# 16-head attention on eight cores: the second sequence prepared beside the first, value weighting before transposed scores, zero multiplications in even steps

## The edit

Period 0 no longer prepares sequence 1: its input moments, normalization, transposition, projections, rotation and splitting now follow those of sequence 0 in periods -2 and -1, and its projections go to banks 2 and 3 of `quad`. Copies of the key rows are issued in another order, and the two loads of the output projection of the second block move from the end of period 0 to behind the placing of the maxima of sequence 0. On TensorE, `weigh` stands before `score_t` in its step. Before `score_t` in steps 2, 4 and 6 of periods 1 to 3, TensorE waits for the maxima of the last chunk and multiplies zeros six times into bank 3 of `quad`; the zero multiplications of periods 0 and 1 get other counts. On VectorE `normalize` stands before `row_max`. The moved bodies of VectorE and ScalarE become functions with unchanged contents (`projected`, `rotate_swapped`, `rotate_straight`, `input_moments`, `keep_xT`, `high_part`).

```diff
--- before.py
+++ after.py
@@ -317,6 +317,9 @@
         def period(p):
             if live(p - 1):
                 place_max(p - 1)
+            if p == 1:
+                load_out(sp, t, window, 0)
+                load_out(sp, t, window, 1)
             if p == -1:
                 place_key_rows(0)
             if live(p + 1):
@@ -326,15 +329,13 @@
                 place_low(p + 1, 0)
                 place_high(p + 1, 1)
                 place_low(p + 1, 1)
-            if p in (-1, 0):
-                place_key_rows(p + 2)
             if p == -1:
+                place_key_rows(1)
+            if p == 0:
                 load_projections(sp, t, window, 0)
                 for name in ("scales", "rope", "head_sum", "mask_q"):
                     sp.dma_start(window[name][:], t["b_" + name]).then_inc(window["sems"]["const_in"], 16)
-            if p == 0:
-                load_out(sp, t, window, 0)
-                load_out(sp, t, window, 1)
+                place_key_rows(2)
 
         for p in PERIODS:
             period(p)
@@ -390,24 +391,29 @@
                 s, i = pair_at(p, k)
                 if live(s):
                     mask(s, i)
-                if k == 3 and live(p + 1) and p >= 0:
+                if k == 3 and live(p + 1) and p > 0:
                     add_rotated(p + 1)
-                if k == 4 and live(p + 1) and p >= 0:
+                if k == 4 and live(p + 1) and p > 0:
                     low_part(p + 1)
+                if (p, k) == (-1, 0):
+                    pool.wait_ge(rstd_set, 2)
+                    pool.wait_ge(xT_mm, 1)
+                    norm_apply(1, xn[:], mean_var, rstd, xn_centred, xn_set)
+                if (p, k) == (-1, 5):
+                    add_rotated(1)
+                    low_part(1)
+                    clear_slots(2)
+                    clear_v(1)
                 if k == 1 and live(p - 3):
                     pool.wait_ge(rstd2_set, count(p - 3, 1))
                     norm_apply(p - 3, z[:, rows(p - 3), :], mean_var2, rstd2, z_centred, z_set)
                 if k == 6 and p == -2:
                     clear_v(0)
                     clear_slots(1)
-                if k == 6 and live(p + 2) and p > -2:
+                if k == 6 and live(p + 2) and p >= 0:
                     pool.wait_ge(rstd_set, count(p + 2, 1))
-                    if live(p + 1):
-                        pool.wait_ge(xT_mm, count(p + 1, 1))
+                    pool.wait_ge(xT_mm, count(p + 1, 1))
                     norm_apply(p + 2, xn[:], mean_var, rstd, xn_centred, xn_set)
-                    if p == -1:
-                        clear_slots(2)
-                        clear_v(1)
                 if (p, k) == (1, 0):
                     pool.wait_ge(window["sems"]["w_hi"], 1)
                     pool_low_weights(nc, window, "w_qk")
@@ -420,15 +426,15 @@
             period(p)
 
     def tensor(pe, fill):
-        def keep_busy(n):
+        def keep_busy(n, bank=bank_o):
 
             for _ in range(n):
-                nc.tensor.matmul(bank_o[:, 0:T], m["idle"][:, 0:128], m["idle"][:], start=True, stop=True,
+                nc.tensor.matmul(bank[:, 0:T], m["idle"][:, 0:128], m["idle"][:], start=True, stop=True,
                                  skip_group_check=True)
 
         def work_bank(s, n):
 
-            return quad[:, n, :] if s == 0 else bank_7
+            return quad[:, 2 * s + n, :] if s < 2 else bank_7
 
         pe.wait_ge(idle_set, 1)
         keep_busy(26)
@@ -439,6 +445,8 @@
             pe.wait_ge(xn_set, count(s, 1))
             if live(s - 2):
                 pe.wait_ge(max_lo_set, count(s - 2, 1))
+            elif s == 1:
+                pe.wait_ge(xT_set, 1)
             for i in range(TILES):
                 last = nc.tensor.transpose(bank_7[:, i * 128:(i + 1) * 128], xn[:, i, :], ident[:])
             last.then_inc(xT_mm, 1)
@@ -451,14 +459,16 @@
             last.then_inc(swap_mm, 1)
 
         def project_qk(s):
-            if s > 0:
+            if s > 1:
                 pe.wait_ge(rot_s_set, count(s, 1))
             for i in range(2):
                 last = nc.tensor.matmul(work_bank(s, 1)[:, i * T:(i + 1) * T], w_qk[:, i, :], xT[s % 2][:], start=True, stop=True)
             last.then_inc(qk_mm, 1)
 
         def project_v(s):
-            if live(s + 1):
+            if s == 0:
+                pe.wait_ge(xT_set, 2)
+            elif live(s + 1):
                 pe.wait_ge(rot_c_set, count(s + 1, 1))
             else:
                 pe.wait_ge(window["sems"]["state_set"], 2)
@@ -483,7 +493,7 @@
             if s > 0 or c > 0:
                 pe.wait_ge(max_set, 2 * count(s, CHUNKS, c - 1))
             else:
-                pe.wait_ge(rot_c_set, 1)
+                pe.wait_ge(rot_c_set, 2)
             for j in range(4):
                 diag = quad[:, j, :].rearrange("p (a n) -> p a n", n=128)[:, 0:4:3, :]
                 nc.tensor.matmul(diag, identb[:], mask_q[:], start=True, stop=False, skip_group_check=True)
@@ -558,18 +568,27 @@
                 if (p, k) == (-1, 0):
                     pe.wait_ge(w_qk_in, 16)
                 if (p, k) == (0, 0):
-                    keep_busy(40)
+                    keep_busy(28)
                     pe.wait_ge(const_in, 16 * N_CONST)
+                if live(p - 2) and k in (1, 3, 5):
+                    weigh(p - 2, (k + 1) // 2)
+                if k == 7 and live(p - 1):
+                    weigh(p - 1, 0)
                 s, i = pair_at(p, k)
+                if live(s) and live(p) and k in (2, 4, 6):
+                    pe.wait_ge(max_set, 2 * count(p, CHUNKS, k // 2 - 1))
+                    keep_busy(6, quad[:, 3, :])
                 if live(s):
                     score_t(s, i)
                 if k == 0 and live(p - 1):
                     transpose_max(p - 1)
                 if k % 2 == 0 and live(p):
                     score(p, k // 2)
-                if live(p - 2) and k in (1, 3, 5):
-                    weigh(p - 2, (k + 1) // 2)
-                if live(p + 1):
+                if (p, k) == (-1, 4):
+                    transpose_x(1)
+                    project_swapped(1)
+                    project_qk(1)
+                if live(p + 1) and p != 0:
                     if k == 1:
                         transpose_x(p + 1)
                     if k == 2:
@@ -580,10 +599,8 @@
                     project_v(p)
                 if k == 7 and live(p - 2):
                     project_out(p - 2)
-                if k == 7 and live(p - 1):
-                    weigh(p - 1, 0)
-                if p == 0 or (p, k) == (1, 0):
-                    keep_busy((8, 6, 4, 4, 6, 6, 8, 8)[k])
+                if p == 0 or p == 1 and k < 3:
+                    keep_busy(8)
                 fill(p, k)
 
         for p in PERIODS:
@@ -618,6 +635,28 @@
                     dve.wait_ge(mT_mm, count(s - 2, 1))
             for i, cols in enumerate((slice(0, 128), slice(T, 2 * T))):
                 nc.vector.tensor_reduce(row_maxs[s % 2][:, i, c:HA:4], quad[:, :, cols], AX.X, ALU.max).then_inc(max_set, 1)
+
+        def projected(s, n):
+            return (quad[:, 2 * s + n, :] if s < 2 else bank_7[:]).rearrange("p (a t) -> p a t", a=2)
+
+        def rotate_swapped(s):
+            dve.wait_ge(swap_mm, count(s, 1))
+            if live(s - 1):
+                dve.wait_ge(qk_set, count(s - 1, 1))
+            else:
+                dve.wait_ge(rope_in["rope_s"], 16)
+            nc.vector.tensor_tensor(rot_s[:], projected(s, 0), rope_s[:], ALU.mult).then_inc(rot_s_set, 1)
+
+        def rotate_straight(s):
+            dve.wait_ge(qk_mm, count(s, 1))
+            if s == 0:
+                dve.wait_ge(rope_in["rope_c"], 16)
+            nc.vector.tensor_tensor(rot_c[:], projected(s, 1), rope_c[:], ALU.mult).then_inc(rot_c_set, 1)
+
+        def input_moments(s):
+            dve.wait_ge(x_in[s], 16)
+            norm_sums(s, stats, stats_set, mv_set)
+            norm_moments(s, stats, mean_var, stats_set, mv_set, xn_set)
 
         def low_max(s):
 
@@ -675,46 +714,33 @@
                     dve.wait_ge(xa_set, count(p - 3, 1))
                     norm_sums(p - 3, stats2, stats2_set, mv2_set)
                     norm_moments(p - 3, stats2, mean_var2, stats2_set, mv2_set, z_set)
+                if live(p - 2) and k in (2, 6):
+                    normalize(p - 2, k // 4)
                 if live(p) and k % 2 == 0:
                     row_max(p, k // 2)
                 if live(p - 2):
                     if k == 1:
                         align_den(p - 2, 0)
-                    if k == 2:
-                        normalize(p - 2, 0)
                     if k == 5:
                         align_den(p - 2, 1)
-                    if k == 6:
-                        normalize(p - 2, 1)
                     if k == 7:
                         dve.wait_ge(out_mm, count(p - 2, 1))
```

(64 more changed lines are left out.)

## The program it belongs to

```python
def _layernorm(x, axis=-1, eps=1e-05):
    m = jnp.mean(x, axis=axis, keepdims=True)
    v = jnp.var(x, axis=axis, keepdims=True)
    return (x - m) / jnp.sqrt(v + eps)

# _L0_attn_ref: D_MODEL = 128, NUM_HEADS = 16, HEAD_DIM = 8
qkv = jnp.einsum('bti,oi->bto', x, W_qkv)
qkv = qkv.reshape(Bsz, Tlen, 3 * NUM_HEADS, HEAD_DIM).transpose(0, 2, 1, 3)
q, k, v = jnp.split(qkv, 3, axis=1)
q = _apply_rope(q, cos_sin)
k = _apply_rope(k, cos_sin)
scores = jnp.einsum('bhqd,bhkd->bhqk', q, k) / np.sqrt(HEAD_DIM).astype(np.float32)
scores = jnp.where(causal[None, None], scores, -jnp.inf)
attn = jax.nn.softmax(scores, axis=-1)
o = jnp.einsum('bhqk,bhkd->bhqd', attn, v)
o = o.transpose(0, 2, 1, 3).reshape(Bsz, Tlen, D_MODEL)
return jnp.einsum('bti,oi->bto', o, W_out)

# the whole
x = x + _L0_attn_ref(_layernorm(x, axis=-1), L0_attn_W_qkv, L0_attn_W_out)
x = x + _L0_ffn_ref(_layernorm(x, axis=-1), L0_ffn_wqkv, ...)
```

## Where the time went without the edit

| what | value |
|---|---|
| time, median of 3 runs | 343.09 us (340.19 to 345.01) |
| the profiled execution, its own time | 346.41 us |
| its span, slowest core (core 0) | 344.7 us |
| spans of the other cores | 333.4 to 337.8 us |
| mean granted TensorE clock, core 0 / others | 0.871 / 0.893 to 0.913 |
| TensorE busy, share of the span | 86% |
| VectorE / ScalarE / GpSimd busy | 60% / 56% / 39% |
| share of the chain that ended last: TensorE | 48% |
| issue / VectorE / GpSimd / ScalarE / DMA | 17% / 10% / 9% / 8% / 4% |

### Its profile

How to read it: one execution, slowest core, us unless ns; L and a number is a source line. 1 busy time by engine, 2 the same in 40 slices (tenths; PEclk the granted TensorE clock), 3 DMA queues, 4 the chain that set the end, 5 groups by cost and what they waited for, 6 DMA issues and landing times.

```text
span 344.7 us, 7880 instructions; the slowest of 8 cores (333.4 to 344.7 us)
## 1 busy us (share of the span) xinstructions
PE 296.9 (86%) x3068; PEld 220.3 (64%) x3068; DVE 207.8 (60%) x402; ACT 191.5 (56%) x427; POOL 136.0 (39%) x171
## 2 busy tenths in 40 slices
PE   7789678967879888797999989999999999888754
PEld 5666345644546646666778768788687787666652
DVE  4356586325324636666958977968688589475412
ACT  2103163414426465483797794877868967846452
POOL 4318082514213727444537444543345334410000
PEclk9989896556555589899999999999999999999975
DMA  6564240120000041223020030020110200200001
GB/s 145 135 178 95 68 91 10 33 60 6 0 2 4 2 109 45 50 69 84 2 63 0 2 65 2 2 64 0 37 29 3 63 0 2 64 17 2 16 0 30
DMA packets 13829, 14.20 MB, mean 41 GB/s; under 512 B 2272, under 2 KB 11744, under 8 KB 13792
## 3 DMA queue, kind: packets, MB, share of 16 engines
q1 hardware_dynamic: 13792, 13.70, 16.3%
HBM read 5.56 MB, written 0.52 MB: 18 GB/s over the span
## 4 chain that ended last, share of the span: by engine, by line
PE 48%; issue 17%; DVE 10%; POOL 9%; ACT 8%; DMA 4%; SPq 3%; POOLq 0%; DVEq 0%; ACTq 0%
PE bank L526 5%; PE bank L426 4%; POOL b_heads L902 3%; PE quad L1077 3%; PE bank L1182 3%; ACT probs L751 3%; PE bank L1136 3%; PE pair L509 2%; PE quad L489 2%; DMA b_rep<-b_rn 2%; POOL b_heads L916 2%; PE quad L1087 2%; DVE b_heads L620 2%; ACT b_p L1476 2%; PE pair L512 2%
## 5 line engine op out<-in xcount | busy, mean ns | idle before, releaser
L902 POOL TENSOR_TENSOR b_heads<-b_rot_c,b_rot_s 128x512 f32<-128x512 f32 x30 | 39.3, 1311 | 53.1 <-DVE b_rot_s L1316 53.1
L751 ACT ACTIVATE probs<-pair 128x768 f32<-128x768 f32 x32 | 25.8, 805 | 48.2 <-PE bank L526 38.0
L1476 ACT ACTIVATE b_p<-quad,b_neg_max 128x128 f32<-128x128 f32 (+1 forms) x128 | 39.0, 408 | 17.0 <-DVE b_neg_max L1294 16.9
L364 POOL TENSOR_SCALAR_AFFINE_SELECT probs<-probs 128x256 f32<-128x256 f32 x64 | 25.9, 430 | 54.6 <-ACT probs L751 54.6
L620 DVE TENSOR_REDUCE b_heads<-quad 128x4 f32<-128x512 f32 (+1 forms) x32 | 29.1, 952 | 28.2 <-PE quad L495 28.2
L916 POOL TENSOR_TENSOR b_heads<-b_heads,b_rep 128x512 f32<-128x512 f32 x16 | 27.1, 1704 | 26.8 <-DMA b_rep<-b_rn 26.8
L1087 PE MATMUL quad<-ident,b_p 128*128 128x128 f32 x192 | 29.0, 279 | 1.0 <-ACT b_p L1476 0.8
L1289 DVE TENSOR_REDUCE b_row_max<-quad 128x4 f32<-128x512 f32 (+1 forms) x32 | 24.8, 817 | 7.4 <-PE quad L1077 7.2
L1087 PEld LDWEIGHTS quad<-ident,b_p 128*128 128x128 f32 x192 | 21.4, 140 | 9.0 <-ACT b_p L1476 7.0
L1303 DVE COPY probs<-quad 128x320 f32<-128x320 f32 x48 | 21.9, 484 | 7.5 <-PE quad L1087 7.3
L1334 DVE TENSOR_TENSOR b_heads<-b_heads,b_rep 128x512 f32<-128x512 f32 x16 | 13.1, 817 | 22.0 <-DMA b_rep<-b_rn 21.9
(11 more groups left out here) (232 smaller groups left out, 747.7 us busy)
## 6 DMA issues: line engine op xcount, KB each, us to landing
b_rep<-b_rn SPq DMA_DIRECT2D x32, 128.0 KB, 2.7
stacks<-parts SPq DMA_DIRECT2D x24, 128.0 KB, 2.5
early<-c_w_dram SPq DMA_DIRECT2D x2, 342.0 KB, 3.2
xa<-L_attn_x_dram SPq DMA_DIRECT2D x4, 128.0 KB, 4.8
b_sq_all<-b_w_qk_dram SPq DMA_DIRECT2D x1, 512.0 KB, 4.2
b_rope<-b_rope_dram SPq DMA_DIRECT2D x1, 512.0 KB, 4.6
b_w_o_all<-b_w_o_dram SPq DMA_DIRECT2D x2, 256.0 KB, 3.9
b_raw_w_qk<-b_w_qk_dram SPq DMA_DIRECT2D x1, 512.0 KB, 3.9
```

The costliest lines, as they stand in the source:

```text
L364: nc.gpsimd.affine_select(out=diag, in_=diag, pattern=[[0, 2], [1, 128]], compare_op=ALU.is_ge, fill=0.0, base=0, channel_multiplier=-1).t ...
L751: nc.scalar.activation(probs[:, at:at + 2, :], pair[:, :, 0:384], ACT.Exp, scale=SCALE_A).then_inc(p_exp, 1)
L902: nc.gpsimd.tensor_tensor(w["heads"][s % 2][u][:], w["rot_c"][u % 2][:], w["rot_s"][u % 2][:], ALU.add).then_inc(s_[("q_summed", "k_summed ...
L1476: nc.scalar.activation(w["p"][:, h % 4, at:at + n], quad[:, h % 4, cols], ACT.Exp, bias=w["neg_max"][:, i, h:h + 1]).then_inc(s_["p"], 1)
```

## Expected

The prediction took attention to be bound by TensorE's clock. From 343 us it took 13 for the clock, added 3 for zeros, took 4 at the start and added 1 for period -1: 330 us, range 318 to 343.

## On the chip

New time over old: 0.950, so faster.

The changed kernel takes 326.56 us (median of 4 runs, 324.72 to 330.44) against 343.41 us for the kernel before (4 runs, 340.19 to 345.01): a ratio of 0.950, 95% interval 0.941 to 0.960. The cores' spans go from 333.4 to 344.7 us down to 316.2 to 323.0 us, and their mean granted clock from 0.871 to 0.913 up to 0.937 to 0.968. A ratio leaves out executions in a slower state, with a lower clock on one die or over 1.5% above the fastest of the same kernel, so it can differ from the quotient of two medians; the profiled execution of the kernel before (346.41 us) is 1.8% above its fastest, though neither die stands out in it (335.7 and 335.8 us).

A forecast was written before the change was run, and what follows sets the result against it.

The forecast's parts named there:

- That the clock bounds attention, and that the change lifts it: Attention, periods 2, 3 and part of 4: TensorE is bound by its halved clock; the change gives 13 us back.
- the stretch: Core 0, slices 7 to 14, some 60 us at about half clock; clock expected back for about two thirds.
- What holds the clock: TensorE in attention: 48 added zeros and weighting first fill the same waits, shrinking gaps before the clock falls; 13 us back.
- The zeros' cost: Periods 1 to 3: 48 added zero multiplications cost some 6 us, part in existing waits, counted as 3 us.
- The gain at the start: Maxima of sequence 0 no longer behind the L122 load, period 0 emptier: 4 us saved, longer period -1 takes 1 us.
- The other side: Attention clock still falls; zeros cost 11.5 us, early gain 3 us: 349 us; chance of over 2% slower 0.11.

## Review

### Why the prediction had the time right, and two of its steps wrong

**The main cause.** The change makes the kernel 16.9 us faster (343.41 to 326.56 us) because TensorE runs periods 2 and 3 of the attention, from the second to the fourth transposition of the maxima, almost without waits and at full clock (granted 1.00, 2.4 GHz, on five of eight cores) where it ran largely at half (0.57 to 0.67 on average). These two periods fall from 51.8 to 35.4 us on the median core. The largest single part of this is an order on VectorE: the normalization of the weighted values queued behind row maxima whose scores TensorE had yet to make, and TensorE waited for it. Putting the normalization ahead of the maxima on the kernel before, and nothing else, gave a ratio of 0.973 (0.959 to 0.986); putting it back in the changed kernel raised its ratio from 0.950 to 0.981 and periods 2 and 3 to 51.1 us. With it, weighting first and the zeros bring the rest: zeros and both orders on the kernel before gave 0.950, the whole gain.

How the order acts on the clock is shown only in part. Alone it raised the clock of these periods to 0.62 to 0.80; everything but this order gave 0.74 to 0.82, and all together 0.83 to 1.00. With both orders and no zeros some cores stayed at 0.50 with hardly a wait left. And in the kernel before the clock fell on all eight cores between 38 and 46 us, ahead of any wait for the normalization. So no single one of these parts holds the clock, and what starts its fall stays open.

**That the clock bounds attention, and that the change lifts it: right, but too small.** The prediction took 13 us back by the clock, in periods 2 and 3 and part of period 4, less 3 us for the zeros, a net of 10 us. Measured as a mean of the eight cores were 15.2 us in periods 2 and 3 and 3.4 us behind them, though not all by the clock: on the core that was slowest before, 12.1 us of the 19.0 us in periods 2 and 3 are shorter busy time at the higher clock and 7.0 us are waits that went. The clock held through these periods on five cores, not for two thirds of the stretch. The stretch was also read short: eight slices of 8.6 us at about half clock are 69 us, not some 60.

**What holds the clock: wrong.** The prediction named the zeros and weighting first, which "fills the same waits". Zeros alone gave 1.002, weighting first alone 1.002. Zeros alone did raise the clock of periods 2 and 3 (to 0.71 to 0.92), but the waits for the normalization stayed, 6.2 us on one core, and no time was gained. With weighting first alone, the wait moved from the output projection to weighting and grew to 2.3 us, since both need the same normalized values. The order on VectorE, which turned out to be the largest single part, was not in the sum, although the profile of before showed the output projection waiting 1.84 us for VectorE.

**The zeros' cost: about right.** 3 us were forecast for 48 of them. On cores at full clock with and without them, period 1 (12 zeros) takes 16.7 against 15.8 us and period 3 (18 zeros) 17.1 against 15.9 us: 2.2 us for 30, and at this rate an estimated 3.5 us for 48. They earn it on other cores: without them the kernel took 333.24 us, as two of eight cores of the profiled execution stayed at half clock (332.9 and 328.1 us span, the others 313.3 to 320.4).

**The gain at the start: wrong.** A net of 3 us was forecast from the emptier period 0 and the copy of the maxima that no longer stands behind a load. The copy did leave the path (the wait of 2.5 us before the first transposed score is gone). But preparing the second sequence first cost 5.2 us, not 1: the first scores came at 21.48 in place of 16.27 us on one core. Periods 0 and 1 gave most of that back, and period 2 opened 0.65 us later than before as a median of the cores (50.3 against 49.65 us), 1.2 us as a mean. The run with both orders and zeros but without this preparation had the same ratio of 0.950.

**The sum.** 330 us were forecast. With the measured means in place, 18.6 us (15.2 and 3.4) for the net 10 us and a loss of 1.2 us for a gain of 3 us, it becomes 330 - 8.6 + 4.2 = 325.6 us, beside 326.56 measured. So two errors stood against each other, and that the forecast came within 3.5 us was in part luck. The other side, a clock that falls all the same, did happen with the zeros alone, and the kernel took 345.39 us.

**How the profile is to be read here.** Busy time hid all this. Between 50 and 70 us, core 0 (columns: window, its length, busy us and instructions of TensorE, its weight loads, VectorE, ScalarE, GpSimd, then granted clock, DMA share, GB/s), before and after:

```profile
50.00:70.00 20.00, 19.09 (x136) 11.24 (x140) 9.95 (x19) 8.51 (x16) 8.70 (x18) 0.61 0.19 42
```

```profile
50.00:70.00 20.00, 19.14 (x208) 12.62 (x212) 12.58 (x23) 10.37 (x19) 9.52 (x20) 1.00 0.22 49
```

The same 19.1 us of busy time hold 136 multiplications at a clock of 0.61 and 208 (18 of them zeros) at 1.00. The Trainium skill, "Trainium Kernel Development and Optimization", Performance Expectations, says that matmul busy time is a bad measure of how near a kernel is to its limit; this trace agrees, with these two rows. The Trainium skill, "TensorE: Matmul & The Clock Gate", Part 1, has a table of two states of the clock, 1.2 and 2.4 GHz; here too the long stretches show 0.50 or 1.00, and values between stand for windows that hold both: the 0.61 above is 1.00 from 50 to 54 us and 0.50 from 56 to 70 us.

### To carry to other kernels

When TensorE falls to half clock in a pipelined stage, look in its waits for work of another engine that could run but is queued behind an instruction waiting for TensorE itself, and move that work ahead; here this one order was worth 2.7% alone (interval 1.4 to 4.1%). Moving the waiting instruction earlier without it only moves the wait (1.002). Zero multiplications alone bought nothing (1.002), but with the waits gone they kept the unlucky cores from long stretches at half clock, and the slowest core sets the time (0.969 to 0.950). Removing the waits alone is no promise of the full clock: without the zeros two cores stayed at half.

### What was not expected of the hardware

The same program, in the same execution, ran at half clock on some cores and at full clock on others for 30 us: without the zeros, the granted clock from 60 to 90 us was 0.50 on one core and 1.00 on another. Periods 2 and 3 took 50.9 us on the one and 34.8 us on the other, with listed waits of only 1.5 and 3.4 us in them. At half clock TensorE had fewer waits (3 against 9), and yet the clock stayed low. On core 0 of the kernel before TensorE was busy for 10.00 us of 10 at a granted clock of 0.50:

```profile
60.00:70.00 10.00, 10.00 (x68) 5.90 (x64) 2.96 (x5) 4.83 (x9) 4.98 (x9) 0.50 0.23 52
```

What sets which core falls was not tried, and stays open.
